# One expert loop with a body per tile count, chunk-wise weight splits and a second product two chunks behind

## The diff under test

The expert stage becomes one loop over units on every engine, with a table of tiles per unit and two flags per unit (it opens, it closes an expert). TensorE has a body for one, two and three tiles; a wide unit's first product is one matmul of 384 columns. The second product runs two chunks behind the first product of the same unit. In the unit that closes an expert the next W1 is split chunk by chunk into the one W1 buffer, and in the unit that opens an expert the next W2 is split: hi on ScalarE, lo on VectorE. GpSimd splits the first expert's weights alone. The raw weights have two slots. ScalarE and VectorE work on 256 columns in units that aren't wide.

```diff
-        w1s = [sb(f"w1s{s}", [P, 2, KD, F], F32R) for s in range(2)]
+        w1s = sb("w1s", [P, 2, KD, F], F32R)
...
+            def unit_first(v, c, e, n_rows):
+
                 if c == 0:
                     pe.wait_ge(xlo_done, v + 1)
+                if c in (0, C // 2):
+                    pe.wait_ge(w_ready[0], e * 2 + (1 if c == 0 else 2))
                 pe.wait_ge(gelu_done, C * v + c - 1)
...
+                        mm = nc.tensor.matmul(hps[:, c % 2, 0:n_rows], w1s[:, a, k, c * P:(c + 1) * P],
+                                              xT[:, bass.ds(v % 2, 1), b, k, 0:n_rows],
+                                              start=(n == 0), stop=(n == 3 * KD - 1))
...
+            def expert_unit(i, e, e_next, next_tiles, n_tiles):
+
+
+                slot = e % 2
+                for c in range(BACK, C):
+                    unit_first(NV + i, c, e, WIDE if n_tiles == JW else UNIT)
+                    if c == 3:
+                        turn_x(NV + i + 1, JW)
+                    unit_second(i, c - BACK, e, slot, n_tiles)
+                for c in range(BACK):
+                    open_unit(i + 1, c, e_next, next_tiles)
+                    unit_second(i, C - BACK + c, e, slot, n_tiles)
...
+            with pe.Fori(0, units - 1) as i:
+                n_tiles, next_tiles = of_unit(pe, tiles_i, i, JW), of_unit(pe, tiles_i, i + 1, JW)
+                e, e_next = of_unit(pe, uexp_i, i, E - 1), of_unit(pe, uexp_i, i + 1, E - 1)
+                with pe.If(n_tiles > 2):
+                    expert_unit(i, e, e_next, next_tiles, 3)
+                with pe.Else():
+                    with pe.If(n_tiles > 1):
+                        expert_unit(i, e, e_next, next_tiles, 2)
+                    with pe.Else():
+                        expert_unit(i, e, e_next, next_tiles, 1)
...
+            def split_hi(m, e, c):
...
+                act.wait_ge(raw_landed[m], e * 16 + 16)
...
+                nc.scalar.activation(dst, src, ACT.Copy).then_inc(w_hi[m], 1)
+
+            def expert_hidden(i, e, opened, closed, n_rows):
+                v = NV + i
+                for c in range(C):
+                    gelu(v, c, ACT.Gelu_apprx_tanh, biasT[:, bass.ds(e * C + (C + c), 1)], n_rows)
+                    hi_h(v, c, n_rows)
+                    if c == 4:
+                        more(i)
+                    with act.If(closed > 0):
+                        split_hi(0, e + 1, c)
+                    with act.Else():
+                        act.nop()
+                    with act.If(opened > 0):
+                        split_hi(1, e + 1, c)
+                    with act.Else():
+                        act.nop()
...
+            def split_lo(m, e, c):
+                slot = bass.ds(e % 2, 1)
+                dve.wait_ge(w_hi[m], C * e + (c + 1))
...
+            def expert_lows(i, e, opened, closed, n_rows, before=None):
+
                 for c in range(C):
+                    if before and c in (1, 2, 3):
+                        expert_y(i - 1, *before, c)
                     if c == 4:
-                        capture(i + 1)
-                        lo_x(NV + i + 1, (NV + i + 1) % 2, WIDE)
...
+                    lo_h(NV + i, c, n_rows)
+                    with dve.If(closed > 0):
+                        split_lo(0, e + 1, c)
...
+                    with dve.If(opened > 0):
+                        split_lo(1, e + 1, c)
```

More of the change, by code:

```diff
@@ L54, in adaln_ffn @@
     GATE, TOK = D, D + E
-    PLAN = (8, 256, 512)
     NEAR = 3
+    PIECES = 4
     LAG = 1
+    BACK = 2
     DL = D + E
@@ L149, in adaln_ffn @@
         last = sb("last", [P, E], F32)
[L150 to L155, removed]
+        last_ue = sb("last_ue", [P, MAXU + 1, E], F32)
+        first_ue = sb("first_ue", [P, MAXU + 1, E], F32)
+        thin_e = sb("thin_e", [P, E], F32)
+        tiles = sb("tiles", [P, MAXU + 1], F32)
+        opens, closes = sb("opens", [P, MAXU + 1], F32), sb("closes", [P, MAXU + 1], F32)
+        tiles_i = sb("tiles_i", [P, MAXU + 1], I32)
+        opens_i, closes_i = sb("opens_i", [P, MAXU + 1], I32), sb("closes_i", [P, MAXU + 1], I32)
         uexp_i = sb("uexp_i", [P, MAXU + 1], I32)
@@ L275, in _ @@
             load_raw(0, 1)
-            load_raw(2, 0)
             for v in range(4, 6):
@@ L308, in _, with during @@
                 fill_tail(e)
-            load_unit(2)
             sp.wait_ge(tail_filled[1], 16 * (E - NEAR))
[L312 to L333, removed]
+            def during(e):
+                lo = sp.value_load(first_i[0:1, bass.ds(e, 1)], min_val=0, max_val=MAXU - 2)
+                hi = sp.value_load(first_i[0:1, bass.ds(e + 1, 1)], min_val=1, max_val=MAXU - 1)
+                for m in range(2):
+                    load_raw(e + 2, m)
+                with sp.Fori(lo + 2, hi + 2) as i:
+                    load_unit(i)
+            with sp.Fori(0, E - 2) as e:
+                during(e)
+            lo = sp.value_load(first_i[0:1, E - 2:E - 1], min_val=0, max_val=MAXU - 2)
+            hi = unit_count(sp)
+            with sp.If(hi - lo > 2):
+                with sp.Fori(lo + 2, hi) as i:
+                    load_unit(i)
+            with sp.Else():
+                sp.nop()
         @block.gpsimd
@@ L361, in hold, with split_first @@
                 pool.sem_inc(pool_held, 1)
[L363 to L375, removed]
+            def split_first(m):
+                hi, lo = ((w1s[:, h].rearrange("p k f -> p (k f)") for h in range(2)) if m == 0 else
+                          (w2s[:, 0, h].rearrange("p c d -> p (c d)") for h in range(2)))
+                hold(raw_landed[m], 16)
+                for n in range(PIECES):
+                    part = slice(n * KD * F // PIECES, (n + 1) * KD * F // PIECES)
+                    nc.gpsimd.tensor_scalar(hi[:, part], wraw[m][:, 0, part], 1.0, 0.0, ALU.mult, ALU.add
+                                            ).then_inc(w_hi[m], C // PIECES)
+                for n in range(PIECES):
+                    part = slice(n * KD * F // PIECES, (n + 1) * KD * F // PIECES)
+                    hold(w_hi[m], (n + 1) * (C // PIECES))
+                    done = nc.gpsimd.tensor_tensor(lo[:, part], wraw[m][:, 0, part], hi[:, part].bitcast(F32),
+                                                   ALU.subtract)
+                done.then_inc(w_ready[m], 2 - m)
+            split_first(0)
+            split_first(1)
             def scatter(v, q):
@@ L382, in scatter @@
                                                 xrow[q][:, j, :], None).then_inc(scattered[q], 16)
[L384 to L388, removed]
+            with pool.Fori(0, NV, 2) as v:
                 for q in range(2):
@@ L399, in add_unit @@
                                             ysb[:, j, :], None, compute_op=ALU.add).then_inc(y_added, 16)
[L401 to L413, removed]
+            with pool.Fori(0, unit_count(pool) - 1) as i:
+                closed = of_unit(pool, closes_i, i, 1)
+                with pool.If(closed > 0):
+                    add_unit(i, JW)
                 with pool.Else():
[L415 to L419, removed]
                     add_unit(i)
[L421 to L428, removed]
             hold(y_added, pool.value_load(last_i[0:1, E - 1:E], min_val=E - 1, max_val=MAXU - 1) * (16 * J) + 16 * (E - 1))
@@ L637, in unit_stage1 @@
                         n += 1
                 mm.then_inc(s1_done, 1)
[L640 to L648, removed]
-                with pe.Else():
[L650 to L666, removed]
@@ L668, in unit_kind, with tile_second @@
-            def unit_kind(i):
-                return pe.value_load(kind_i[0:1, bass.ds(i, 1)], min_val=0, max_val=3)
-            def expert(e, s):
-                plan = pe.value_load(plan_i[0:1, bass.ds(e, 1)], min_val=0, max_val=PLAN[2] * 4 - 1)
-                units, lo = plan % PLAN[0] + 1, plan // PLAN[0] % (PLAN[1] // PLAN[0])
-                wide, wide_before = plan // PLAN[1] % 2, plan // PLAN[2]
-                with pe.Fori(0, units) as u:
-                    own, end = (u + (MAXT - 1)) // MAXT, (u + (MAXT + 1) - units) // MAXT
-                    expert_body(lo + u, e, w1s[s], own, own if s else own * -1 + 1,
-                                pe.snap(wide * end), pe.snap(wide_before * (own * -1 + 1)))
+            def tile_second(c, slot, j):
+                for n, (a, b) in enumerate(SPLITS):
+                    mm = nc.tensor.matmul(yps[:, j, 0:D], hT[:, a, c, j * P:(j + 1) * P],
+                                          w2s[:, bass.ds(slot, 1), b, c, :],
+                                          start=(c == 0 and n == 0), stop=(c == C - 1 and n == 2))
+                return mm
@@ new lines, in second_waits, with unit_second @@
+            def second_waits(i, c, e, j):
+                if j == 0:
+                    pe.wait_ge(hsplit_done, C * (NV + i) + c + 1)
+                    if c == 0:
+                        pe.wait_ge(w_ready[1], e + 1)
```

(196 more changed lines are left out.)

113 lines of the change are left out of this document (51 added, 62 removed).

## The computation

```python
h = gelu(einsum('bnd,hd->bnh', x, fc1_w) + fc1_b, approximate=False)
shared = einsum('bnh,sh->bns', h, fc2_w) + fc2_b
expert_x = einsum('bnh,bph->bnp', h, experts_w[indices]) + experts_b[indices][:, None, :]
xt = concatenate([shared, expert_x], -1).reshape(N, 256)
...
S = sigmoid(xt @ Wg)                    # 8 experts
G, I = top_k(S, 2)
h = gelu(einsum('nd,edf->enf', xt, W1) + b1[:, None, :])     # W1: 8 x 256 x 1024
y = einsum('enf,efd->end', h, W2) + b2[:, None, :]           # W2: 8 x 1024 x 256
out = x + einsum('ne,end->nd', combine, y)
```

## Baseline

| | before |
|---|---|
| median of 3 runs, us | 462.02 (458.61 to 464.77) |
| profiled execution, us | 459.46 |
| span in the profile, us | 457.8 |
| TensorE busy, us (share) | 398.2 (87%) |
| VectorE / ScalarE / GpSimd busy, us | 257.1 / 227.0 / 186.6 |
| granted TensorE clock, mean | 0.934 |
| L627 (first product, extra 128 columns), matmuls | 240 |

### One profiled run, no edit

The page is one execution under the profiler, slowest core; times in us unless marked ns, Lnnn a source line. Parts: engine busy times, 40 slices in busy tenths (PEclk is TensorE's granted clock), DMA queues, the critical chain, the costliest instruction groups (busy, mean ns, idle before and its releaser), DMA issues.

```text
span 457.8 us, 11202 instructions
## 1 busy us (share of the span) xinstructions
PE 398.2 (87%) x3283; PEld 388.3 (85%) x3284; DVE 257.1 (56%) x549; ACT 227.0 (50%) x453; POOL 186.6 (41%) x116
## 2 busy tenths in 40 slices
PE   8398999999983977999995969998899999999960
PEld 7397999999982867999995969988899999999860
DVE  3164467556757155646579695558755553655420
ACT  4234565555521073654462637767577765454400
POOL 2055122235336013346288964219642211627052
PEclk9677899999998897999998889999899999999995
DMA  7882414221414290354344534352443223412132
GB/s 185 262 312 82 176 47 135 87 71 50 139 49 167 73 244 11 129 89 97 129 116 138 126 127 70 58 123 50 138 70 59 57 49 71 101 36 25 13 38 32
DMA packets 33756, 46.14 MB, mean 101 GB/s; under 512 B 2776, under 2 KB 30112, under 8 KB 33568
## 3 DMA queue, kind: packets, MB, share of 16 engines
q1 hardware_dynamic: 25472, 35.69, 24.5%
q0 software_dynamic: 7584, 9.85, 12.9%
q10 hardware_dynamic: 672, 0.24, 0.6%
HBM read 32.28 MB, written 15.59 MB: 105 GB/s over the span
## 4 chain that ended last, share of the span: by engine, by line
PE 74%; issue 8%; DVE 4%; POOL 3%; SPq 3%; DMA 2%; ACT 2%; POOLq 0%; DVEq 0%; ACTq 0%
PE hps L635 21%; PE yps L653 19%; PE yps L461 10%; PE hps L450 9%; PE hps L627 6%; PE xps L470 3%; PE yps L647 2%; DVE hT L871 2%; SPq L241 2%; PE yps L577 1%; DMA cbias<-in_L_cond_experts_b 1%; PE hps L577 1%; POOL out_rows L398 1%; POOL w1s L371 1%; ACT hT L762 1%
## 5 line engine op out<-in xcount | busy, mean ns | idle before, releaser
L871 DVE TENSOR_TENSOR hT<-g,hT 128x384 fp32r<-128x384 f32 (+1 forms) x200 | 149.3, 764 | 123.6 <-ACT hT L762 108.3
L756 ACT ACTIVATE g<-hps,biasT 128x384 f32<-128x384 f32 (+1 forms) x200 | 109.2, 546 | 101.4 <-PE hps L635 66.3
L635 PE MATMUL hps<-xT,w1s 128*128 x768 | 118.1, 294 | 18.6 <-issue 18.6
L762 ACT ACTIVATE hT<-g 128x384 fp32r<-128x384 f32 (+1 forms) x200 | 97.9, 491 | 51.8 <-PE yps L653 28.5
L398 POOL DMA_INDIRECT out_rows<-ysb,yidx x39 | 78.8, 2021 | 109.4 <-DVE yidx L1102 102.4
L635 PEld LDWEIGHTS hps<-xT,w1s 128*128 128x128 f32 x768 | 103.7, 198 | 21.1 <-issue 20.8
L653 PE MATMUL yps<-w2s,hT 128*128 x768 | 114.4, 288 | 0.0
L653 PEld LDWEIGHTS yps<-w2s,hT 128*128 128x128 f32 x768 | 101.3, 193 | 0.6
L450 PE MATMUL hps<-xT,fc1T 128*128 128x256 f32 x384 | 58.7, 294 | 1.6 <-ACT g L756 1.1
L461 PE MATMUL yps<-fc2T,hT 128*128 (+1 forms) x384 | 58.2, 293 | 1.9 <-DVE rows L894 1.6
L450 PEld LDWEIGHTS hps<-xT,fc1T 128*128 128x128 f32 x384 | 52.3, 199 | 2.7 <-ACT g L756 1.8
(11 more groups left out here) (134 smaller groups left out, 288.8 us busy)
## 6 DMA issues: line engine op xcount, KB each, us to landing
raw<-in_L_ffn_W SPq DMA_DIRECT2D x16, 1024.0 KB
xu<-expert_rows SPq DMA_DIRECT2D x18, 397.5 KB, 3.3
expert_rows<-fill SPq DMA_DIRECT2D x8, 397.5 KB, 4.6
xu<-in_x SPq DMA_DIRECT2D x8, 256.0 KB, 2.9
raw<-in_L_cond_fc_w SPq DMA_DIRECT2D x3, 512.0 KB, 5.8
b2bc<-in_L_ffn_b SPq DMA_DIRECT2D x1, 1024.0 KB, 13.8
out_rows<-ysb,yidx POOLq DMA_INDIRECT x39
raw<-in_L_cond_fc_w SPq DMA_DIRECT2D x2, 256.0 KB, 3.4
```

The source lines that it names most:

```text
L635: mm = nc.tensor.matmul(hps[:, c % 2, 0:UNIT], w[:, a, k, c * P:(c + 1) * P], cols(b, k, 0, UNIT), start=(n == 0), stop=(n == 3 * KD - 1))
L756: nc.scalar.activation(g[:, c, 0:n_rows], hps[:, c % 2, 0:n_rows], func, bias=bias).then_inc(gelu_done, 1)
L762: nc.scalar.activation(hT[:, 0, c, 0:n_rows], g[:, c, 0:n_rows], ACT.Copy).then_inc(hhi_done, 1)
L871: nc.vector.tensor_tensor(hT[:, 1, c, 0:n_rows], g[:, c, 0:n_rows], hT[:, 0, c, 0:n_rows].bitcast(F32), ALU.subtract).then_inc(hsplit_done, 1)
```

## Measured

The kernel now needs 13.4% more time.

The changed kernel takes 520.0 us (median of 10 runs, 517.41 to 528.92) against 462.02 us: 1.134 times the time before, 95% interval 1.127 to 1.141. It is 58 us slower; 434 had been forecast. Ratios compare the fast runs of both kernels alone, so they differ from the quotient of the medians, which is 1.126 here.

A forecast was written before the change was run, and what follows sets the result against it. The prediction took TensorE to bound the expert stage, losing most there through GpSimd. Its sum was 462 - 13 - 5 - 17 - 3 + 10 = 434 us, range 419 to 456.

The forecast's parts named there:

- 13 us of gaps: TensorE's idle gaps before first products from 205 us on, 13.2 us, expected to go nearly whole without GpSimd's later weight splits.
- 5 us of slow clock: Slow TensorE clock behind those gaps in the expert stage, some 5 us expected to go with them.
- a wide unit's first product as one matmul of 384 columns: On TensorE, the extra 128 columns stop being a matmul of their own: 0.074 us saved each, 240 counted, 17 us.
- The new price: One TensorE matmul of 384 columns was put at most at 1.5 times 0.118, or 0.177 us.
- The old price: A wide unit's separate 128-column matmul on TensorE was put at 0.133 us, beside 0.118 for 256 columns.
- a shorter end: At the kernel's end fewer adds of the unit before are still under way, which may give 3 us.
- ScalarE gives back 10 us: ScalarE's gelu, rounding and weight copy, 1.27 us per chunk beside TensorE's 1.42, were charged with 10 us lost.
- before waits and two branches: Proviso on ScalarE's 1.27 us per chunk: waits and two branches come on top, not priced in that figure.
- the strongest way to no gain: Waits and branches cost ScalarE 0.5 us per chunk, pacing split units at 1.8 us: 36 us back, about 460.

## Looking back

### Why the forecast was wrong

The main cause of the slowdown is the register work at the head of each expert unit. The change made one loop with data-dependent bodies, and for it TensorE, ScalarE and VectorE read four, four and six table values into registers per unit, one after the other, 0.6 to 0.7 us each, with every product of the unit behind them. With one packed word per unit in their place the kernel took 455.7 us instead of 520.0; with the units written out, so that no read, branch or loop was left there, it took 416.5. So 64 of the 104 us that the control of the loop costs went with the extra reads, and the other 39 hang on the branches, the loop turns, the address arithmetic in registers and the one read that remains. The parts don't add up in the other direction: the same number of unused reads, put into the written-out kernel, cost 40 us by themselves (456.6 beside 416.5), so some of the 64 show only together with the rest of the control; why is open. And it isn't a matter of the new order: as many unused reads put into the kernel before raised it from 461.9 to 515.3 us.

Point by point:

- Step: GpSimd's weight splits go, and with them 13 us of gaps and 5 us of slow clock. The mechanism was right. The subtractions of 384 columns fell from 0.866 to 0.555 us on average, and none stretches to 7.53 us for two any more. With the units written out TensorE's gaps before first products fell from 13.2 us to 0.1, while 4.3 us before second products are new, so 9 us net:

```profile
L621 PE MATMUL yps<-w2s,hT 128*128 128x256 f32 x786 | 114.2, 284 | 4.3 <-DVE hT L861 3.8 <-DVE rows L1069 0.5
...
L613 PE MATMUL hps<-xT,w1s 128*128 128x256 f32 x480 | 69.2, 280 | 0.1
```

  The 5 us of slow clock were not measured by themselves; the mean granted clock from 205 us to the end rose from 0.95 to 0.98. The Trainium skill, "SBUF — State Buffer", section "SBUF: two separate sides", says that a VectorE instruction with two SBUF inputs and a GpSimd instruction that reads SBUF share a port pair, which the one that starts first holds for the whole instruction; the 7.53 us beside GpSimd's 4.62 agree.
- Step: a wide unit's first product as one matmul of 384 columns saves 0.074 us on each of 240, 17 us (0.074 times 240 is 17.8). The new price was right: six such matmuls are 1.06 us in the chain of waits, 0.177 each, the estimate to the digit. The old price was too high. The 0.133 us was busy time, in which the extra matmuls overlap those behind them; from start to start six extra ones took 0.62 us before (376.35 to 376.97) and the six of 256 columns behind them 0.76, together 1.38. So 0.32 us is saved per chunk, 0.053 per matmul and 13 us in all.

```profile
376.35 0.78 PE L627 MATMUL hps<-xT,w1s 128*128 x6
376.97 0.92 PE L635 MATMUL hps<-xT,w1s 128*128 x6
377.73 0.88 PE L653 MATMUL yps<-w2s,hT 128*128 x6
...
213.76 1.06 PE hps L607 x6
```

- Step: a shorter end, 3 us. Right: from TensorE's last product to the end of the span 15.5 us passed before (442.34 to 457.8) and 12.3 after (505.17 to 517.5).
- Left out of the sum: an expert with at most 128 rows now makes its second product for one tile instead of two. The second products fell from 936 (768, 96 and 72 by their three lines) to 888, and 48 at 0.118 us are 5.7 us.
- Together these are 13.2 + 5 + 17 + 3 + 5.7 = 44 us, and the kernel with its units written out came out 45 us below the one before (0.898 of its time). That the two agree is in part luck: the terms that could be measured come to 9 + 13 + 3 + 5.7, or 31 us, and the other 14, in which the higher clock and the loops and reads of the kernel before may have a part, were not taken apart. The gains are real, and they were more than eaten.
- Step: ScalarE gives back 10 us, since gelu, rounding and a weight copy fill 1.27 of TensorE's 1.42 us per chunk. Wrong for nearly every unit: with the units written out, a unit of 256 rows that carries one split takes 12.4 us, as one without. Where it holds is a one-tile unit with two copies per chunk, which the forecast had named: there ScalarE paced TensorE at 1.42 us per chunk and left it idle for 1.01 and 0.47 us. A wide unit with two copies per chunk showed no such wait. And units without a split are hit in full in the changed kernel, 19.0 instead of 12.4 us, so the copies can't be what slows those.
- The step that failed: "before waits and two branches" was the whole account of control. It charged two branches per chunk to ScalarE and left out the head of the unit, where three engines read the tables (the diff shows TensorE's four). The sum had no term for these reads, which cost 40 us by themselves and 64 with the rest of the control around them; the strongest way to no gain, 0.5 us per chunk on ScalarE, looked at ScalarE's chunks and not at the head of the unit, and stopped at 460.
- The price could be had from the trace of the kernel before. ScalarE made one such read per unit there, and its sequencer's records give 0.28 us for the load and 0.152 for the register operations behind it (the middle of three durations is the median, in ns):

```profile
L836 ACTq TENSOR_LOAD <-uexp_i x16: 274/280/291, 170.8 to 411.8; - x16
L836 ACTq FUSED_REGOPS  x16: 152/152/162, 171.1 to 412.1; - x16
```

At 0.45 us a read, with the check of 0.018, four to six in a row make an estimated 1.8 to 2.7 us a unit and 29 to 43 us over 16 units, as much as the whole gain that was forecast. Measured, four on TensorE took 2.85 us and six on VectorE 4.0. The Trainium skill, "Runtime: NRT & Kernel Launch", section "Instruction fetch mechanics", gives about 200 ns for a load into a register. The trace shows 274 to 314 ns (medians) for the load alone and some 0.7 us between the starts of two reads on VectorE, so the measurement decides. The same section names the fetch behind a taken branch whose target isn't in the current window as one reason why run-time control flow is expensive and kernels prefer full unrolling. That it is expensive agrees with 416.5 us written out beside 520.0; no run here separates such fetches.

### What to carry to other kernels

A value that an engine reads into a register at run time is work on that engine's queue, though no busy time shows it: count the reads at the head of each loop body, price them by the sequencer's records of a kernel that has one, and set them against the lead that the pipeline has there. Read one packed word and take the fields out in registers; do it on every engine of the chain, since the rows of reads run side by side: packing on TensorE alone gave nothing, on ScalarE and VectorE 27 us, on all three 68 (by the ratios to the kernel before; 64 by the medians). In the kernel before, TensorE and VectorE read their values once per expert and kept them in registers for all its units; this change gave up that cheap way of control.

### What the runs showed of the hardware

- A table value read into a register takes about 0.30 us on TensorE and VectorE and 0.28 on ScalarE for the load, and with the address and bound operations 0.6 to 0.7 us; TensorE stands still for it when its queue is empty. Four reads on TensorE were 2.85 us without a matmul.
- TensorE's clock makes such gaps dearer. The mean granted clock was 0.95 in the packed and the written-out kernel, 0.934 in the kernel before and 0.887 in the changed one; behind a gap of 2.85 us twelve products took 2.57 us instead of 1.68. In the changed kernel the stretches before, behind and well behind TensorE's gap of 2.71 us (busy time of each engine, then the granted clock) stand at 2.4, 1.2 and 2.4 GHz:

```profile
326.00:328.50 2.50, 2.50 (x23) 2.50 (x22) 0.43 (x1) 0.72 (x2) 0.00 (x0) 1.00 0.00 0
332.00:335.00 3.00, 2.68 (x12) 2.39 (x12) 2.37 (x7) 1.79 (x5) 0.00 (x0) 0.50 0.00 0
336.00:339.00 3.00, 3.00 (x28) 3.00 (x27) 1.47 (x5) 1.72 (x5) 1.55 (x1) 1.00 0.00 0
```
- A single branch is cheap beside a read: VectorE's 192 compare-and-branch records at one line have a median of 47 ns, and in the chain of waits some 0.14 us with nothing shown follow one (323.07 to 323.20). But they are many: branches, loop turns, address arithmetic and one read are 39 us of the 520.0.

```profile
L1155 DVEq COMPARE_BRANCH  x192: 43/47/63, 159.9 to 500.6; - x192
```
